# Identity products on TensorE in front of some of its waits, in a post-norm transformer layer

### Which function is being tuned?

```python
q = (x @ Wq.T + bq).reshape(B, S, H, D)      # H = 32, D = 32
k = (x @ Wk.T + bk).reshape(B, S, H, D)
v = (x @ Wv.T + bv).reshape(B, S, H, D)
scores = jnp.einsum('bshd,bsgd->bshg', q, k) * inv_sqrt_d
scores = jnp.where(scores > THRESH, scores, -jnp.inf)
attn = jax.nn.softmax(scores, axis=-1)
out = jnp.einsum('bshg,bsgd->bshd', attn, v).reshape(B, S, Hd) @ Wo.T + bo
x = layernorm(x + out)
xf = x / 128.0
inter = silu(xf @ w_gate.T) * (xf @ w_up.T)                  # 2752 wide
inter_q = jnp.trunc(jnp.clip(inter * 128.0, -128.0, 127.0)).astype(jnp.int8)
down = inter_q.astype(jnp.float32) @ w_down.T
out = jnp.trunc(jnp.clip(down * 128.0, -128.0, 127.0)).astype(jnp.int8)
x = layernorm(x + out)
```

### What does the change do?

A function `keep_on(count)` issues `count` matmuls of the 128 x 128 bf16 identity by itself into the first 128 columns of a PSUM bank that nobody reads at that time. It is called at four places of TensorE's program: 80 products before the attention's `probs_by_v(TAIL)` (once), 32 before `turn_x1(i, 0)` in `both` (three times), 32 before the first `b11` of each half, and after the first products of each half (32 in the first half, 80 in the second). Three waits for the copy out of that bank are added in front of them.

```diff
+FILL_SHORT = 32
+FILL_LONG = 80
...
         scores(TAIL, TAIL * SOFTMAX_STEPS)
+        start["keep_on"](FILL_LONG)
         probs_by_v(TAIL)
...
+    def keep_on(count):
+
+        for _ in range(count):
+            nc.tensor.matmul(bank[3][:, 0:P], ident_bf[:], ident_bf[:], start=True, stop=True)
...
                 pe.wait_ge(hand["o_copied"], ATT_BATCHES)
+            pe.wait_ge(turned1_copied[1], i)
+            keep_on(FILL_SHORT)
             turn_x1(i, 0)
             project(pe, i + 1, 0)
             turn_x1(i, 1)
...
             rest_product(chunk, rest_ps[1], 1, "a12", True, True).then_inc(rest_multiplied, 1)
             if chunk == 0:
                 pe.wait_ge(turned1_copied[0], per_u)
+                pe.wait_ge(turned1_copied[1], per_u - 1)
+            keep_on(FILL_SHORT)
             multiply(chunk, first(0), "b11", begin=True)
...
             for name in FIRST_OPS[2:]:
                 multiply(chunk, first(0), name, begin=True)
+            if chunk == 0:
+                pe.wait_ge(turned1_copied[1], per_u)
+            keep_on(FILL_LONG if chunk else FILL_SHORT)
```

More of the change, by code:

```diff
@@ L2154, in later_programs @@
             {"load_o": load_o, "load_next_o": load_next_o, "load_x": load_x,
-              "split_hi": split_hi, "split_lo": split_lo, "project": project_first})
+              "split_hi": split_hi, "split_lo": split_lo, "project": project_first,
+              "keep_on": keep_on})
 def build(nc, ins, out):
```

### Where does the old version spend its time?

One profiled execution on the slowest core, in us unless ns is written; L12 is line 12 of the kernel. 1 busy time (PEld: TensorE's weight loads), 2 busy tenths in 40 slices (PEclk: granted clock), 3 DMA queues, 4 the chain that ended last, 5 costly groups with the idle time before them and its releaser, 6 DMA issues.

```text
span 2059.3 us, 29042 instructions
## 1 busy us (share of the span) xinstructions
PE 1970.4 (96%) x10376; PEld 1603.9 (78%) x10376; DVE 1355.2 (66%) x1891; ACT 972.4 (47%) x1276; POOL 161.7 (8%) x92
## 2 busy tenths in 40 slices
PE   8999999999968999889999999999899999999997
PEld 6878888888856777668888888888678888888885
DVE  3234676676567865587777778566887777776546
ACT  4335666666646741354444444322654454455222
POOL 0001211211113211000000002000000000002000
PEclk9999999999987999999999999999999999999999
DMA  6459569669377358911111111743521111114222
GB/s 201 147 182 243 167 164 243 191 174 248 106 210 207 129 173 261 337 52 61 61 41 61 61 42 47 247 153 116 214 71 41 61 61 41 61 41 148 74 74 92
DMA packets 217938, 273.14 MB, mean 133 GB/s; under 512 B 107920, under 2 KB 169488, under 8 KB 213392
## 3 DMA queue, kind: packets, MB, share of 16 engines
q1 hardware_dynamic: 217872, 272.25, 43.0%
HBM read 205.11 MB, written 67.11 MB: 132 GB/s over the span
## 4 chain that ended last, share of the span: by engine, by line
PE 82%; DVE 5%; DMA 5%; SPq 4%; issue 2%; ACT 1%; POOL 0%; ACTq 0%; DVEq 0%
PE bank L2002 39%; PE tile_ps L798 22%; PE bank L2043 15%; PE bank L1103 2%; DMA x<-o_scratch 1%; SPq L396 1%; PE pv_ps L821 1%; PE scores_ps L810 1%; SPq L387 1%; SPq L1121 1%; PE proj_ps L859 1%; DMA x_sum_scratch<-x_sums 1%; SPq L370 1%; DMA v_in<-qkv_scratch 1%; SPq L435 1%
## 5 line engine op out<-in xcount | busy, mean ns | idle before, releaser
L798 PE MATMUL tile_ps<-x_hi,w_hi 128*128 128x512 f32 x768 | 302.6, 394 | 9.4 <-DVE x_lo L668 9.2
L798 PE MATMUL tile_ps<-x_lo,w_hi 128*128 128x512 f32 x768 | 299.8, 390 | 0.0
L798 PE MATMUL tile_ps<-x_hi,w_lo 128*128 128x512 f32 x768 | 299.5, 390 | 0.0
L673 DVE TENSOR_TENSOR w_lo<-w_raw,w_hi 128x1024 fp32r<-128x1024 f32 x96 | 124.5, 1296 | 230.8 <-ACT w_hi L536 229.6
L2043 PE MATMUL bank<-inner,down_hi 128*128 128x512 f32 x704 | 226.8, 394 | 1.4 <-DVE down_lo L1616 1.4
L2043 PE MATMUL bank<-inner,down_lo 128*128 128x512 f32 x672 | 215.3, 391 | 0.0
L2002 PE MATMUL bank<-s_hi,t_hi 128*128 128x512 f32 x504 | 199.2, 395 | 6.9 <-issue 3.6
L2002 PE MATMUL bank<-s_hi,t_lo 128*128 128x512 f32 x504 | 197.7, 392 | 0.0
L2002 PE MATMUL bank<-s_lo,t_hi 128*128 128x512 f32 x504 | 196.2, 389 | 0.0
L798 PEld LDWEIGHTS tile_ps<-x_hi,w_hi 128*128 128x128 f32 x768 | 144.6, 188 | 44.8 <-DVE w_lo L673 8.0
L798 PEld LDWEIGHTS tile_ps<-x_hi,w_lo 128*128 128x128 f32 x768 | 144.6, 188 | 30.4
(11 more groups left out here) (168 smaller groups left out, 3749.3 us busy)
## 6 DMA issues: line engine op xcount, KB each, us to landing
w_raw<-in_w_qkv SPq DMA_DIRECT2D x96, 512.0 KB, 4.0
pair_raw<-in_w_gu SPq DMA_DIRECT2D x84, 512.0 KB, 4.2
qkv_scratch<-stage SPq DMA_DIRECT2D x96, 256.0 KB, 3.2
down_raw<-in_w_d SPq DMA_DIRECT2D x32, 704.0 KB, 4.1
q_in<-qkv_scratch SPq DMA_DIRECT2D x32, 256.0 KB, 7.0
k_in<-qkv_scratch SPq DMA_DIRECT2D x32, 256.0 KB, 9.8
v_in<-qkv_scratch SPq DMA_DIRECT2D x32, 256.0 KB, 12.5
o_scratch<-o_out SPq DMA_DIRECT2D x16, 512.0 KB, 7.6
```

Of the source, the lines that this page charges most:

```text
L673: nc.vector.tensor_tensor(w_lo[s][:], w_raw[s][:], w_hi[s][:].bitcast(F32), ALU.subtract).then_inc(w_ready[s], 1)
L798: last = nc.tensor.matmul(tile_ps[s][:], w[s][:, k, :], x[:, k, :], start=(k == 0 and n == 0), stop=(k == KT - 1 and n == 2))
```

### What were the times without the change?

| | before |
| --- | --- |
| median of 3 runs | 2061.48 us |
| profiled execution, its own time | 2061.05 us |
| its span in the profile | 2059.3 us |
| TensorE busy (PE) | 1970.4 us (96%) |
| VectorE busy (DVE) | 1355.2 us (66%) |
| ScalarE busy (ACT) | 972.4 us (47%) |
| mean granted clock of TensorE | 0.979 of full speed |
| share of the chain of waits: PE, DVE, DMA, DMA queue | 82%, 5%, 5%, 4% |

### Did it help?

The kernel needs nearly the same time, 0.32% more.

The changed kernel took 2068.95 us (median of 8 runs, 2067.88 to 2071.1), the kernel before 2062.56 us in 8 runs beside it (2059.67 to 2065.41): ratio 1.0032, 95% interval [1.0021, 1.0043]. That is 6.4 us more by the medians and 6.6 us by the ratio. The profiled execution of the changed kernel took 2068.04 us, with a span of 2066.2 us; that of before took 2061.05 us.

A forecast was written before the change was run, and what follows sets the result against it. The prediction took the chain of waits as the bound, with TensorE carrying it from 829 to 891 us. Terms -1.6 - 1.3 + 1.8 = -1.1 us took 2061.5 to a forecast of 2060.3 us, range 2056.0 to 2063.0.

The forecast's parts named there:

- that clock won back behind a rest is time won on the path: Output projection and first half's `b11`: 2.6 us and 1.6 us lost at the lower clock both stand in the chain of waits.
- the products in front of the other waits of gate/up cost nothing: Gate/up: only the 32 products after the second half's rest products were charged, +1.8 us; the other places were called off the path.
- 32 products in the second half on the path, +1.8 us: Second half, after the rest products: 32 products inside 10.93 us of TensorE without a gap on the path cost 1.8 us.
- The 2.70 us rest is nearly filled, gain 1.6 us: Before the first half's `b11`: 32 products of about 1.8 us nearly fill the rest, saving 1.6 us of slow matmuls.
- Half of the 2.6 us behind the 5.03 us rest is saved: Output projection, transposes near 829 us: 32 products leave 3.2 of 5.03 us idle, saving about half of 2.6 us (1.3).
- TensorE carries the path from 829 to 891: Late output projection into gate/up: the chain of waits runs through TensorE from 829 to 891 us.
- The rest in front of VectorE's chain is off the path, TensorE's clock there is worth nothing: Gate/up: the second half's long rest ends at 1490.79 us while the chain is on VectorE (1480 to 1503); no gain.
- The 80 products at the end of attention are worth nothing: End of attention: the chain goes through the DMA queue (12.25 us from 595.18), so TensorE's clock there gains nothing.
- The products in the projection before 829 are off the path: Output projection before 829 us: the chain is in DMAs, so the products there were given no gain or cost.
- The strongest rival named beforehand: Rest of 2.70 us: products cannot overlap it and the clock falls anyway; +1.8 us twice, no gain, 2065.1 us.

### Why was the prediction wrong?

A loss of 1.8 us and gains of 2.9 us were forecast, 2060.3 us in all and at most 2063.0. The kernel takes 2068.95 us. Below, `b11`, `t2` and `b22` are products of gate/up, a rest is a stretch in which TensorE is idle, and the nine traces are those of the kernel before, of the whole change (two) and of six kernels with a part of it.

**The main cause.** Two steps failed: that clock won back behind a rest is time won on the path, and that the products in front of the other waits of gate/up cost nothing. The products shorten no wait of the path, and in gate/up they add about 4.4 us to it, of the 6.6 us measured. 1.9 us are the 32 products in the second half, behind the rest products, where TensorE had no rest: 22.9 us from there to `t2` in every trace with them, 21.0 in every trace without. The other 2.5 us are the lower clock, moved from a place off the path onto it. With the first rest of a half filled, TensorE is early at the next wait, rests longer there (3.7 us instead of 2.1 in the first half), and resumes at 1.2 GHz with work that sets the end: `t2` to `b22` takes 4.7 us in the mean of six traces instead of 3.2 in the first half (+1.5), and 4.2 in the mean of seven instead of 3.2 in the second (+1.0). 1.9 + 1.5 + 1.0 = 4.4. The way from the first half's `b11` to the end agrees: 1199.3 us in the mean of the five traces with all products of gate/up, 1194.9 in the two with none. With the products of gate/up alone the kernel took 1.0016 of the time before [1.0005, 1.0028], 3.3 us more. No run had the three added waits without the products. In the traces TensorE stands at them for 0.3 us at most, and there a longer wait follows.

**"32 products in the second half on the path, +1.8 us": right.** It is 1.9 us.

**"The 2.70 us rest is nearly filled, gain 1.6 us": wrong, no gain in the changed kernel.** TensorE began the products ahead of that place 0.4 us earlier than before (855.49 instead of 855.93) and VectorE's operand came 2.1 us later (865.60 instead of 863.54), so 0.32 us of waiting, 1.96 us of products and a remaining rest of 2.84 us stood there, and the matmuls behind it were at the lower clock again. From this `b11` to the first `t2` both kernels took 18.63 us. In the three traces with a rest of 2.84 or 2.85 us behind these products the stage took 18.6 to 19.8 us; in the four where 0 to 2.43 us were left it took 17.0 to 17.1, the 1.6 us that were forecast. In two of these four the clock then fell behind the next rest, of 2.17 us in front of `t2`, and the 1.6 us were lost again (10.9 us from this `t2` to the next rest's end instead of 9.3). How much of the rest is left is set by when VectorE's operand comes, not by TensorE.

**"Half of the 2.6 us behind the 5.03 us rest is saved": wrong on the path.** The 2.6 us are 2.4 by the starts of the rows. The clock did stay up: the transposes took 1.09 us instead of 1.97, and TensorE went from them to the rest products in 24.84 us instead of 26.93, 2.1 us less. But nothing came of it, because the step "TensorE carries the path from 829 to 891" was false. It was read from a chain that shows the 2.70 us in front of `b11` as "issue". They were a wait for VectorE. The timeline of VectorE in the kernel before shows it:

```profile
856.98 2.50 DVE L1616 TENSOR_TENSOR s_lo<-s_raw,s_hi 128x512 fp32r<-128x512 f32 x4 [3.30 <-ACT s_hi L1359]
...
863.54 1.29 DVE L1616 TENSOR_TENSOR b_lo<-pair_raw,b_hi 128x512 fp32r<-128x512 f32 x2
```

The first of the two `b_lo` splits ends just before `b11` starts at 864.33. In all nine traces `b11` starts 7.3 to 7.4 us after that `s_lo`: 864.33 - 856.98 here, 866.34 - 859.04 with the whole change. In front of `s_lo` stands a transfer, the read of `s_raw` from `x_sum_scratch`, whose landing releases `s_hi` on ScalarE. The issue of the transfer and that `s_hi`, in the kernel before and in the changed one:

```profile
847.09 0.33 SPq L1142 DMA_DIRECT2D s_raw<-x_sum_scratch  x1
856.32 2.19 ACT L1359 CAST s_hi<-s_raw 128x512 fp32r<-128x512 f32 x4 [4.04 <-DMA s_raw<-x_sum_scratch]
```

```profile
846.39 0.33 SPq L1150 DMA_DIRECT2D s_raw<-x_sum_scratch  x1
858.39 2.18 ACT L1367 CAST s_hi<-s_raw 128x512 fp32r<-128x512 f32 x4 [5.37 <-DMA s_raw<-x_sum_scratch]
```

With the change the transfer was issued 0.7 us earlier and landed 2.1 us later: it took 12.0 us instead of 9.2. In the three traces where TensorE kept its clock from the transposes on and the issue came 15.7 to 15.8 us after them, the transfer took 12.0 to 12.6 us; in the six others the issue came 17.2 to 18.2 us after them and the transfer took 8.5 to 10.8. What TensorE gained before `b11` was handed back in that wait. Why the transfer was slower there stays open.

**"The rest in front of VectorE's chain is off the path, TensorE's clock there is worth nothing": right, and incomplete.** `b11` to `t2` of the second pair takes 9.5 us in all nine traces, with and without the products and at either clock. What was missed is the second rest behind the first: the lower clock cost nothing in front of that wait, and the filled rest moved it behind the wait, onto the path. With the 32 products after the first products of the first half left out, the second rest was 2.15 us again and `t2` to `b22` 3.18 us.

**"The 80 products at the end of attention are worth nothing": no gain is seen.** They took 4.64 us and left a rest of 4.41, and the matmuls behind it were at the lower clock in some traces.

**"The products in the projection before 829 are off the path": open.** With the products at the end of attention and in the projection alone the kernel took 1.0015 of the time before [1.0000, 1.0029]. The change without the one or without the other took 1.0010 and 1.0011, less than the whole change (1.0032 and 1.0034) in both cases. So 2 us of the 6.6 or more may come from here. One stage in the traces leans that way: from the transposes near 829 us to the landing of the `s_raw` transfer it is 27.8 us in the mean of the six traces with the products in the projection and 26.7 in the three without, with single values of 25.7 to 28.4 that overlap. The start of the first half's `b11` lies anywhere from 859.63 to 869.33 us, and neither place alone explains where; without any of these products it started at 864.33 and at 867.77 us.

The strongest rival named beforehand (the 2.70 us cannot be overlapped and the clock falls anyway, 2065.1 us) came nearer to the time, in part by luck. Its first half was wrong: the products overlap with that wait, and `b11` came 7.3 us after `s_lo` with and without them. Its second half was right in the changed kernel: the clock did fall.

### What carries over to other kernels?

Before TensorE is kept busy in a rest, follow the stage on to the next wait: if it is ahead of the engines that feed it, the higher clock only lengthens the next rest, and the clock may then fall in front of work that sets the end. If a rest is worth filling, it is the last one before a long stretch without waits, not the ones in front of it; no run here tried that. Put nothing where there is no rest in each iteration (here one place served two halves and had a rest in only one). Where a chain of waits says "issue" in front of a product with a semaphore wait, look up when that product's operands were made before calling the stretch TensorE's.

### What did the runs show of the hardware?

- The same rest does not always cost the same. Behind rests of 3.67 to 3.74 us in front of the first half's `t2`, 12 matmuls and the way to `b22` took 5.28 us in three traces and 4.11 to 4.17 in three others: in the first case all 12 were at 1.2 GHz, in the others the clock rose or fell on the way. In the second half rests of 2.12 to 2.31 us in front of `t2` were followed by slow matmuls in four of the traces with the 80 products, and rests of 2.13 and 2.14 us in two others by none. The Trainium skill (TensorE: Matmul & The Clock Gate, The HAM clock gate) says that the unit that gates the clock looks at activity in a free-running rhythm that does not start with the kernel, so that the number of slow matmuls differs from run to run. The traces agree: in the two traces of the same changed kernel the second half's `t2` to `b22` took 3.19 us behind a rest of 2.13 us and 5.29 us behind one of 3.74, and in the first half rests that differ by 0.07 us had 4.11 to 5.28 us behind them.
- A mean granted clock says nothing on the time by itself: 0.985 with the change and 0.979 before, at 6.6 us more. Part of the difference is clock won in front of waits, as from 830.65 us on.
- GpSimd's addition `x_tok` (5.2 to 5.7 us for two) fell upon VectorE's `x_sums` additions in eight of the nine traces. VectorE's took 2.75 to 2.88 us there instead of 0.69. The timeline of VectorE in the changed kernel:

```profile
781.96 0.68 DVE L1644 TENSOR_TENSOR x_sums<-x_sums 128x512 f32<-128x512 f32 x1
782.56 2.88 DVE L1645 TENSOR_TENSOR x_sums<-x_sums 128x512 f32<-128x512 f32 x1
785.48 2.78 DVE L1647 TENSOR_TENSOR x_sums<-x_sums 128x512 f32<-128x512 f32 x1
788.29 0.69 DVE L1649 TENSOR_TENSOR x_sums<-x_sums 128x512 f32<-128x512 f32 x1
```

GpSimd's two additions ran there from 782.47 for 5.24 us. The Trainium skill (GPSIMD Engine Reference, Specifications) says that GpSimd shares its SBUF interfaces with VectorE and contends with VectorE instructions that have two SBUF inputs. The traces agree: each slow sum took about as long as one of GpSimd's additions beside it (5.24/2 = 2.6 us). In the one trace of before GpSimd began at 784.58 us, when VectorE was in the last of its sums (from 784.23, 0.69 us), so a comparison with that trace alone would have charged the change with it.
